# Edge gathers as straight-line code with their index columns named in place, and slot releases signalled by the next product

## What was changed

GpSimd's loop over node tiles is written out in full, 49 tiles with 16 gathers each. Each gather takes its indices straight from its column of `src_col`; the copy into `src_now`, its two tiles and its semaphore are gone. The marker matmuls and their PSUM bank are gone too. `group_summed` is now incremented by the first matmul of the product that follows the group on TensorE (q after group 0, k after group 1, v after group 2), and after group 3 by the first matmul into `ps_kv`.

```diff
--- before.py
+++ after.py
@@ -129,7 +129,7 @@
     return last
 
 
-def product(pe, out, left, right, chunks=C, ready=None):
+def product(pe, out, left, right, chunks=C, ready=None, began=None):
 
     for c in range(chunks):
         if ready:
@@ -137,6 +137,8 @@
         for a, b in ((1, 0), (0, 1), (0, 0)):
             last = pe.matmul(out, left[a][:, c, :], right[b][:, c, :],
                              start=c == 0 and a == 1, stop=c == chunks - 1 and a + b == 0)
+            if began and c == 0 and a == 1:
+                last.then_inc(began, 1)
     return last
 
 
@@ -1405,7 +1407,6 @@
         with scope:
             sb, ps = sb_in(scope), ps_in(scope)
             ring = sb("gathered", [P, GPT, GE, 2, D], F16)
-            src_now = [sb(f"src_now{b}", [P, GPT * GE], I32) for b in (0, 1)]
             one_hot = sb("one_hot", [P, 2, GE, P], F16)
             x_rows = [sb(f"x_rows_b{b}", [P, D], F32) for b in (0, 1)]
             xn_t = [sb(f"xn_t{n}", [P, C, P], F32R) for n in ("hi", "lo")]
@@ -1415,10 +1416,9 @@
             ps_turn = ps("ps_turn", [P, 512])
             ps_qv, ps_k, ps_kv = ps("ps_qv", [P, 512]), ps("ps_k", [P, 512]), ps("ps_kv", [P, 512])
             ps_sum = ps("ps_sum", [P, 2, 512])
-            ps_mark = ps("ps_mark", [P, 512])
 
             landed = [sem(f"group_landed{g}") for g in range(GPT)]
-            src_copied, group_summed = sem("src_copied"), sem("group_summed")
+            group_summed = sem("group_summed")
             one_hot_built, pair_summed, pair_added = sem("one_hot_built"), sem("pair_summed"), sem("pair_added")
             x_loaded = [sem(f"x_loaded_b{b}") for b in (0, 1)]
             xn_set, xn_turned, xn_hi_set, xn_lo_set = sem("xn_set"), sem("xn_turned"), sem("xn_hi_set"), sem("xn_lo_set")
@@ -1439,22 +1439,16 @@
 
                 @block.gpsimd
                 def _(pool):
-                    def gather(t, b, j):
-                        pool.wait_ge(group_summed, GPT * t + 1)
-                        settle(pool)
-                        pool.tensor_copy(src_now[b][:, :], src_col[:, bass.ds(GPT * GE * t, GPT * GE)]
-                                         ).then_inc(src_copied, 1)
-                        pool.wait_ge(src_copied, t + 1)
+                    for t in range(NT):
                         for g in range(GPT):
                             pool.wait_ge(group_summed, GPT * t + g + 1)
                             settle(pool)
                             for e in range(GE):
+                                at = (GPT * t + g) * GE + e
                                 pool.indirect_dma_start(
                                     ring[:, g, e, :, :].rearrange("p a d -> p (a d)"), None, table,
-                                    bass.IndirectOffsetOnAxis(src_now[b][:, g * GE + e:g * GE + e + 1], 0)
+                                    bass.IndirectOffsetOnAxis(src_col[:, at:at + 1], 0)
                                 ).then_inc(landed[g], 16)
-
-                    node_tiles(pool, gather)
 
                 @block.tensor
                 def _(pe):
@@ -1487,20 +1481,21 @@
                                                      start=e == 0 and part == 0, stop=e == GE - 1 and part == 1)
                             last.then_inc(pair_summed, 1)
                             pe.reg_add(pair, now, 1)
-                        pe.matmul(ps_mark[0:2, 0:2], zeros[:, 0:2], zeros[:, 0:2], start=True, stop=True
-                                  ).then_inc(group_summed, 1)
 
                     def tile(t, b, j):
                         pe.wait_ge(xn_set, t + 1)
                         turn(pe, ps_turn, x_rows[b], ident[:, :]).then_inc(xn_turned, 1)
                         sum_group(t, 0)
                         pe.wait_ge(xn_lo_set, t + 1)
-                        product(pe, ps_qv[:, :], xn_t, [w[:, :, 0:D] for w in w_t]).then_inc(q_ready, 1)
+                        product(pe, ps_qv[:, :], xn_t, [w[:, :, 0:D] for w in w_t],
+                                began=group_summed).then_inc(q_ready, 1)
                         sum_group(t, 1)
-                        product(pe, ps_k[:, :], xn_t, [w[:, :, D:2 * D] for w in w_t]).then_inc(k_ready, 1)
+                        product(pe, ps_k[:, :], xn_t, [w[:, :, D:2 * D] for w in w_t],
+                                began=group_summed).then_inc(k_ready, 1)
                         sum_group(t, 2)
                         pe.wait_ge(q_set, t + 1)
-                        product(pe, ps_qv[:, :], xn_t, [w[:, :, 2 * D:3 * D] for w in w_t]).then_inc(v_ready, 1)
+                        product(pe, ps_qv[:, :], xn_t, [w[:, :, 2 * D:3 * D] for w in w_t],
+                                began=group_summed).then_inc(v_ready, 1)
                         sum_group(t, 3)
 
                         pe.wait_ge(k_set, t + 1)
@@ -1509,6 +1504,8 @@
                             cols = slice(c * P, (c + 1) * P)
                             last = pe.matmul(ps_kv[:, cols], v[:, cols], k[:, cols], start=False, stop=False,
                                              skip_group_check=True)
+                            if c == 0:
+                                last.then_inc(group_summed, 1)
                         last.then_inc(kv_summed, 1)
 
                     node_tiles(pe, tile)
```

## The program it belongs to

```python
xn = _layernorm(x, axis=-1)
# graph convolution: sum over edges, one row per edge
H = X @ W
msgs = H[src] * norm[:, None]
out = jax.ops.segment_sum(msgs, dst, num_segments=N) + b
# linear attention
qkv = (x @ qkv_weight.T).reshape(B, N, 3, C)
q = jax.nn.relu(qkv[:, :, 0]); k = jax.nn.relu(qkv[:, :, 1]); v = qkv[:, :, 2]
vk = jnp.einsum('bnhc,bnhd->bhcd', v_pad, kf)
x = x + gnn(xn) + mix(xn)
x = x + ffn(_layernorm(x))
```

## Baseline

| what | us |
|---|---|
| median of 3 runs | 2382.07 (2380.49 to 2385.72) |
| profiled execution, first to last instruction (span) | 2384.4 |
| TensorE busy | 1860.2 (78%) |
| VectorE busy | 1328.6 (56%) |
| GpSimd busy | 1261.2 (53%) |
| ScalarE busy | 598.6 (25%) |
| of GpSimd: L1452, 784 gathers | 749.6 |
| of TensorE: L1486, 1952 matmuls of the sums | 458.1 |

### One profiled run, no edit

One profiled execution on the slowest core, in us unless ns is written; L12 is line 12 of the kernel. 1 busy time (PEld: TensorE's weight loads), 2 busy tenths in 40 slices (PEclk: granted clock), 3 DMA queues, 4 the chain that ended last, 5 costly groups with the idle time before them and its releaser, 6 DMA issues. The chain is left out here.

```text
span 2384.4 us, 41438 instructions
## 1 busy us (share of the span) xinstructions
PE 1860.2 (78%) x9997; PEld 1316.8 (55%) x9998; DVE 1328.6 (56%) x2746; ACT 598.6 (25%) x1090; POOL 1261.2 (53%) x1269
## 2 busy tenths in 40 slices
PE   2770888899999999999997999998941999999200
PEld 1660455555555555555554777776631888878200
DVE  3788344444444444555555999998541444444454
ACT  0754111111111111111111222221631666656100
POOL 0221777777777777777773455554575111120476
PEclk9999999999999999999998999999975999999655
DMA  4306777777777777777774233332365566655687
GB/s 158 123 0 227 229 226 217 222 228 228 229 217 227 223 226 220 225 224 220 228 216 148 93 113 112 106 117 102 121 261 219 192 204 203 198 180 187 199 271 232
DMA packets 181009, 451.10 MB, mean 189 GB/s; under 512 B 24845, under 2 KB 25870, under 8 KB 180986
## 3 DMA queue, kind: packets, MB, share of 16 engines
q0 software_dynamic: 80128, 263.26, 37.2%
q1 hardware_dynamic: 80418, 149.13, 18.8%
q10 hardware_dynamic: 20440, 38.45, 4.4%
HBM read 339.11 MB, written 111.63 MB: 189 GB/s over the span
## 5 line engine op out<-in xcount | busy, mean ns | idle before, releaser
L1452 POOL DMA_INDIRECT gathered<-gather_table,src_now x784 | 749.6, 956 | 272.2 <-issue 224.2
L1486 PE MATMUL ps_sum<-gathered,one_hot 128*128 128x512 f16 x1952 | 458.1, 382 | 71.0 <-DMA gathered<-gather_table,src_now 48.9
L1565 DVE TENSOR_SCALAR one_hot<-iota,tile_start,dst_col 128x128 bf16 x976 | 247.2, 337 | 242.7 <-issue 242.6
L1486 PEld LDWEIGHTS ps_sum<-gathered,one_hot 128*128 x1952 | 175.8, 98 | 313.2 <-issue 130.3
L1553 DVE TENSOR_TENSOR acc<-acc,ps_sum x245 | 168.3, 687 | 279.8 <-PE ps_sum L1486 277.3
L138 PE MATMUL ps_qv<-w_qkv_thi,xn_tlo 128*128 128x512 f32 x392 | 165.0, 421 | 0.0
L138 PE MATMUL ps_qv<-w_qkv_thi,xn_thi 128*128 128x512 f32 x392 | 154.6, 394 | 0.0
L138 PE MATMUL ps_qv<-w_qkv_tlo,xn_thi 128*128 128x512 f32 x392 | 154.1, 393 | 0.0
L241 POOL TENSOR_TENSOR acc<-proj_t,g 128x512 f32 (+1 forms) x49 | 63.4, 1294 | 169.7 <-DVE g L359 169.7
L963 DVE TENSOR_TENSOR s_tlo<-s,s_thi 128x256 fp32r<-128x256 f32 x106 | 69.8, 663 | 132.5 <-ACT s_thi L927 132.5
L864 POOL DMA_INDIRECT chosen<-expert_rows,place_now x98 | 104.8, 1069 | 37.2 <-issue 21.6
(11 more groups left out here) (308 smaller groups left out, 4261.3 us busy)
## 6 DMA issues: line engine op xcount, KB each, us to landing
rows<-sorted_rows SPq DMA_DIRECT2D x55, 512.0 KB, 3.7
expert_rows<-y SPq DMA_DIRECT2D x53, 512.0 KB, 3.0
gathered<-gather_table,src_now POOLq DMA_INDIRECT x784, 3.8
q_rows<-q ACTq DMA_DIRECT2D x49, 256.0 KB, 3.8
proj_rows<-q_rows SPq DMA_DIRECT2D x49, 256.0 KB, 2.8
x_rows<-acc SPq DMA_DIRECT2D x49, 256.0 KB, 2.0
x_e<-x_rows SPq DMA_DIRECT2D x49, 256.0 KB, 3.2
x_rows_b<-in_x SPq DMA_DIRECT2D x48, 256.0 KB
```

What stands on the lines that cost most here:

```text
L1452: pool.indirect_dma_start(ring[:, g, e, :, :].rearrange("p a d -> p (a d)"), None, table, bass.IndirectOffsetOnAxis(src_now[b][:, g * GE + ...
L1486: last = pe.matmul(ps_sum[:, half, :], one_hot[:, half, e, :], ring[:, g, e, part, :], start=e == 0 and part == 0, stop=e == GE - 1 and pa ...
L1565: last = dve.tensor_scalar(one_hot[:, half, e, :], iota[:, :], start, dst_col[:, bass.ds(at * GE + e, 1)], ALU.add, ALU.is_equal)
```

## Timing with the edit

New time over old: 0.9829, so faster.

The kernel after the change takes 2342.76 us (median of 4 runs, 2339.8 to 2346.67), against 2381.28 us before (4 runs, 2380.22 to 2385.72): 38.5 us less. The ratio is 0.9829 with a 95% interval of 0.9811 to 0.9847, so the kernel is faster. The profiled execution has a span of 2339.8 us, 44.6 us under that of before; part of this is the scatter of single executions.

The account below looks back on a forecast made before the run. GpSimd's issue of gathers was taken to bound most of the edge stage, TensorE its late part. Savings of 30 us in 37 tiles and 5 us in 12 make 35 us: 2382 - 35 = 2347 us, range 2332 to 2366 us.

Parts of the forecast that it names:

- GpSimd sets the pace, and a tile loses 0.80 us to the copy: Most of the edge stage: GpSimd's step between tiles takes 2.05 us with the index copy, against 1.25 us within a tile.
- The irregular issue of 0.27 us a tile stays: GpSimd's gathers in the edge stage: occasional hiccups of the issue, 0.27 us a tile, were left in the forecast time.
- the forecast's 50 us: Edge stage: the gain if the full saving came everywhere, 39 us, and the hiccups of the gather issue went too.
- A marker costs TensorE 0.1 us: TensorE in the edge stage: each marker matmul delays the product behind it by 0.1 us, 0.4 us a tile.
- TensorE limits the last 12 tiles, which give 5 us: Late edge stage: TensorE has little idle time, so 12 tiles gain only 0.45 us each, 5 us.
- The other 37 tiles give 30 us, all from the copy: Edge stage before the late part: 37 tiles gain 0.80 us each from GpSimd's missing copy, 30 us.
- the later release of the slots: Edge stage: slots for gathered rows are released some 0.5 us later, but GpSimd is seldom held by it.
- The strongest way to the other side: GpSimd's written-out gathers must be fetched as they run; stalls of 1.0 us a tile give about 2390 us; slower 0.05.

## Afterwards

### Why the prediction was right: GpSimd's copy, and late in the stage the markers with it

The main cause of the gain is that GpSimd no longer copies index columns between its gathers. With only this copy put back into the new kernel the time was 2381.3 us, beside 2384.9 us for the kernel before on the same chip: all but some 3 us of the gain was gone. With the copy gone and only the marker matmuls put back it was 2356.3 us, 28.6 us less than before. With the loop kept and the copy moved to ScalarE it was 2345.5 us (ratio to before 0.9846), close to the new kernel (0.9829).

**GpSimd sets the pace, and a tile loses 0.80 us to the copy: the wait is right, the size a little too large.** The forecast set a step of 2.05 us with the copy against 1.25 us without. Its own terms, 0.95 us for the gather, 0.21 us for the copy and 0.84 us of idle time, add up to 2.00 us, which is also what the trace of before has. Without the copy the step is 1.26 us, so a tile loses 0.74 us. The 784 gathers start within 993.0 us and not 1030.2 us, 37 us less. The terms: 48 steps times 0.74 us are 35.6 us. Four steps of 3.0 us were in the kernel before, each behind the first gather of a tile and 13 tiles (about 274 us) apart; they are gone, 7.0 us more. Taken back are 5.4 us, since the other steps within tiles last 1.269 us in the mean and not 1.261 us. By the Trainium skill, Perfetto Trace Analysis, DMA Instruction — SWDGE (GPSIMD), what the profile shows of such a gather ends when its descriptors are generated, not when the data has moved. The trace agrees: a gather is shown with 0.95 us and its rows land 3.8 us (median) after the issue, while the next gather starts at 1.26 us. So in most of the stage GpSimd's issue of the gathers sets the pace and not their landing, and the copy between two of them was paid in full, with the idle time behind it.

**The irregular issue of 0.27 us a tile stays: about right in the sum, not in its parts.** With the step at 2.00 us it was 0.32 us a tile, and the forecast's 50 us for a change that removes it too would be 52 us by its own terms (39 and 13 us). The steps within tiles add up to 934.1 us before and 932.5 us after. But the four long steps, 7.0 us, went with the copy, and the other steps grew by 5.4 us. That the two nearly cancel is luck. The four steps hang on the copy in a way that the traces don't explain: they occur in all three kernels that copy on GpSimd, whether with a loop or written out, and in none of the three others.

**A marker costs TensorE 0.1 us: wrong, it costs 0.29 us.** The forecast took the time from the marker's start to the product's. But the marker also starts late, 1.83 us behind the start of the last sum, where without it the product starts after 1.55 us. From the start of the last sum to the second matmul of the product it is 2.26 us with it and 1.97 us without. By the Trainium skill, TensorE: Matmul & The Clock Gate, Wait — 56ns, not 53.3ns?, matmuls start no closer than about 25 ns however small they are. The trace agrees with that floor, 0.10 us from marker to product, but the floor is no price of a marker: one behind the sums costs more than ten times that. What holds the marker up was not tried.

**TensorE limits the last 12 tiles, which give 5 us: half right, and the size too small.** They gave 10.0 us, and the end of the stage behind them 1.0 us. With markers put back beside the new gathers these tiles took 256.9 us, against 258.2 us before and 248.2 us after: TensorE was the bound as soon as the copy was gone. But with the copy alone put back, and no markers, they took 258.5 us. So TensorE was not the only limit there. With only the markers taken away, and the copy left, they took 256.5 us. GpSimd was as near the bound, and neither half gave more than 2 us of the 10.0 us by itself.

**The other 37 tiles give 30 us, all from the copy: the number right, partly by luck.** By the start of the 37th tile 29.7 us were gained. With the markers put back beside the new gathers only 24.3 us were, so 5.4 us of it hung on the markers, to which the forecast gave nothing in these tiles; the copy's part was smaller than forecast. Together it is 40.7 us at the end of the stage, against a forecast of 35, and 38.5 us in the medians.

**The markers are worth little by themselves, and 13 us beside the other half.** Alone, with the copy left on GpSimd, their removal gave some 3 us (ratio 0.9989): TensorE's waits for gathered rows rose from 48.9 to 78.9 us. With the copy gone, the same edit is the difference between ratios of 0.9883 and 0.9829. In the kernel with the markers back GpSimd waited for slots near the end, up to 1.5 us at a time, which the new kernel doesn't show: its longest idle time between gathers is 0.32 us. So the later release of the slots, which the forecast took as harmless, held GpSimd nowhere. It is also less late than the forecast's 0.5 us: the marker ended 2.00 us after the start of the last sum, and the matmul that now gives the signal ends 2.13 us after it.

**The strongest way to the other side did not come.** The forecast named stalls of GpSimd's written-out stream, 1.0 us a tile. No step between two gathers of the new kernel is longer than 1.8 us, and the kernel that keeps the loop and has the copy on ScalarE issues its gathers in 994.3 us, no faster than the 993.0 us of the written-out one.

### What to carry to other kernels

Where an engine issues one gather after another and others wait for it, price what stands between two of them by the step from start to start, not by its busy time: here 0.21 us of copy cost 0.74 us, 48 times. If two engines are both near the bound, price each half of a change with the other half in place; an edit worth 3 us alone was worth 13 us once the first bound had moved. And the cost of a tiny matmul is read from the work before it to the work behind it in a trace that lacks it, since it can delay its own start.

### What the runs showed of the hardware that was not expected

- A matmul of 2 x 2 values between sums of 128x512 and a product takes 0.29 us from TensorE, though the profile shows it with 0.16 us and the next matmul starts 0.10 us behind it.
- Three kernels with a small copy on GpSimd between the gathers of two tiles have four steps of 3.0 us each, every 13 tiles; three without it have none. Why is open.
- The gathers are a little longer in the kernels without the copy on GpSimd, with the loop or without it: medians of 953, 953 and 957 ns, against 946, 947 and 949 ns with it. Why is open.
